# Attention with heads of 32: maxima four tiles ahead in place of eight, the shift turned later, joined loads, another order of set-up

**Trace summary.** How to read it: one execution, slowest core, us unless ns; L and a number is a source line. 1 busy time by engine, 2 the same in 40 slices (tenths; PEclk the granted TensorE clock), 3 DMA queues, 4 the chain that set the end, 5 groups by cost and what they waited for, 6 DMA issues and landing times. The chain is left out here.

```text
span 4889.4 us, 74839 instructions
## 1 busy us (share of the span) xinstructions
PE 4336.1 (89%) x27888; PEld 2741.4 (56%) x27888; DVE 2996.7 (61%) x4451; ACT 2392.3 (49%) x3721; POOL 2015.5 (41%) x1795
## 2 busy tenths in 40 slices
PE   8998799987998699986998799999999688898987
PEld 7887444435886444435887577777777532333332
DVE  2113477744555577744553588888888568677772
ACT  2112377762322377762222588888888432333222
POOL 2112577764443577764443320101000266566662
PEclk9999799998999899998999899999999897998988
DMA  5442433312222433312222311112010310111111
GB/s 213 162 151 108 131 93 105 104 37 98 93 91 68 126 102 105 97 44 93 92 94 74 125 37 44 35 33 62 26 32 26 117 43 26 35 54 42 61 35 52
DMA packets 214446, 387.10 MB, mean 79 GB/s; under 512 B 34704, under 2 KB 78608, under 8 KB 206896
## 3 DMA queue, kind: packets, MB, share of 16 engines
q1 hardware_dynamic: 214064, 381.88, 24.4%
HBM read 278.99 MB, written 102.76 MB: 78 GB/s over the span
## 5 line engine op out<-in xcount | busy, mean ns | idle before, releaser
L740 DVE CUSTOM_DVE_ANT_0 at_unused<-at_score,at_mask 128x1024 f32<-128x1024 f32 x512 | 606.7, 1215 | 293.4 <-PE at_score L566 236.3
L721 ACT ACTIVATE at_probs_t<-at_flat,at_key_bias 128x512 f32<-128x512 f32 x1024 | 648.3, 684 | 266.8 <-PE at_flat L584 252.8
L652 POOL TENSOR_TENSOR at_pair<-at_probs_t 128x512 f32<-128x512 f32 x512 | 641.4, 1285 | 163.0 <-ACT at_probs_t L721 152.2
L1077 DVE CUSTOM_DVE_ANT_0 at_probs<-at_score,at_mask 128x1024 f32<-128x1024 f32 x512 | 617.3, 1220 | 108.5 <-PE at_score L917 82.3
L932 PE MATMUL at_half<-at_ident,at_probs 128*128 128x128 f32 x4096 | 569.4, 283 | 58.3 <-issue 44.0
L1036 ACT ACTIVATE at_probs<-at_probs,at_low 128x1024 f32<-128x1024 f32 x512 | 594.2, 1161 | 0.2 <-DVE at_low L1077 0.2
L932 PEld LDWEIGHTS at_half<-at_ident,at_probs 128*128 128x128 f32 x4096 | 453.4, 144 | 186.2 <-DVE at_probs_t L1067 93.7
L584 PE MATMUL at_flat<-at_q_st,at_k_st 128*128 128x512 f32 x1024 | 423.2, 454 | 31.3 <-ACT at_probs_t L721 17.9
L2298 POOL TENSOR_TENSOR mix_y<-mix_r_t,mix_state 128x512 f32<-128x512 f32 x256 | 328.1, 1286 | 248.2 <-DVE mix_state L2465 199.2
L1032 ACT COPY at_probs_t<-at_half 128x512 f32<-128x512 f32 x608 | 347.8, 589 | 166.5 <-PE at_half L932 159.6
L584 PEld LDWEIGHTS at_flat<-at_q_st,at_k_st 128*128 128x128 f32 x1024 | 173.3, 188 | 380.6 <-ACT at_probs_t L721 225.9
(11 more groups left out here) (298 smaller groups left out, 8420.4 us busy)
## 6 DMA issues: line engine op xcount, KB each, us to landing
at_k_st<-spill_k SPq DMA_DIRECT2D x384, 128.0 KB, 2.6
at_q_st<-spill_q SPq DMA_DIRECT2D x576, 64.0 KB, 2.3
ff_w_fc<-in_w_fc SPq DMA_DIRECT2D x128, 256.0 KB, 2.7
ff_w_pr<-in_w_pr SPq DMA_DIRECT2D x128, 256.0 KB, 3.0
mix_w_big<-in_m_big SPq DMA_DIRECT2D x31, 1024.0 KB, 4.8
spill_k<-kv_k_hi SPq DMA_DIRECT2D x72, 256.0 KB, 2.0
spill_k<-kv_k_lo SPq DMA_DIRECT2D x72, 256.0 KB, 2.3
spill_v<-kv_v_st SPq DMA_DIRECT2D x72, 256.0 KB, 2.0
```

Of the source, the lines that this page charges most:

```text
L652: last = pool.tensor_tensor(pair[(4 * n + kp) % 3][:, j, :], probs_t[2 * kp % 4][:, j, :], probs_t[(2 * kp + 1) % 4][:, j, :], ALU.add)
L721: act.activation(probs_t[k % 4][:, j, :], flat[j % 2][:, :], ACT.Exp, bias=key_bias[:, col:col + 1], scale=-1.0).then_inc(s_exp, 1)
L740: dve.tensor_tensor_reduce(out=unused[t % 2][:, :], in0=buffer(n, t)[:, :], in1=mask[b % 2][:, :], scale=1.0, scalar=3.0e38, op0=ALU.add, ...
L1077: dve.tensor_tensor_reduce(out=probs[t % RING][:, :], in0=score[:, t % 2, :], in1=mask[b % 2][:, t // HPG, :], scale=1.0, scalar=3.0e38, o ...
```

**Starting point.**

| what | us |
| --- | --- |
| median of 3 runs (lowest to highest) | 4888.9 (4885.88 to 4891.43) |
| profiled execution / its span | 4891.4 / 4889.4 |
| first layer: first transfer issued / first flat product starts | 521.31 / 574.20 |
| starts of the first flat product of steps 0 to 7 of one unit, then of the next unit's step 0 | 767.94, 771.29, 775.52, 778.88, 783.10, 787.57, 791.82, 796.04, 800.27 |
| GpSimd in that unit, pairs of weights (L652) | 774.62 to 779.62, 782.15 to 787.15 |
| PE busy / DVE busy / ACT busy, whole span | 4336.1 / 2996.7 / 2392.3 |

**Reference program.**

```python
q = (x @ q_w + q_b).reshape(B, LQ, H, HD).transpose(0, 2, 1, 3)
k = (encoder_hidden_states @ k_w + k_b).reshape(B, LK, H, HD).transpose(0, 2, 1, 3)
v = (encoder_hidden_states @ v_w + v_b).reshape(B, LK, H, HD).transpose(0, 2, 1, 3)
scale = 1.0 / np.sqrt(HD).astype(np.float32)
scores = jnp.einsum('bhqd,bhkd->bhqk', q, k) * scale
mask = encoder_attention_mask[:, None, None, :]
scores = jnp.where(mask, scores, jnp.finfo(scores.dtype).min)
attn = jax.nn.softmax(scores, axis=-1)
out = jnp.einsum('bhqk,bhkd->bhqd', attn, v)
```

**Modification.** Score tiles run four ahead of the step loop in place of eight, so in steps 0 to 5 TensorE does tiles 4 to 15 of the next unit and in steps 6 and 7 tiles 0 to 3 of the one after. The shift is turned and placed at the end of step 6 in place of 4; the reciprocals stay in steps 4 and 5, one behind each tile's extreme. The 24 loads of a unit's queries and keys become 12 of the same bytes in all. At the start VectorE sets the ones of the first key buffer, GpSimd prepares the first buffer and the mask before the other two buffers, and TensorE waits for the constants only ahead of the first turn.

```diff
-    LOADS = 24 * 16
+    LOADS = 12 * 16
-    AHEAD = 8
+    AHEAD = 4
+    TURN = (TILES - AHEAD) // 2
...
+        def tiles_of(n, k):
+            first = TILES * (n + 1) + AHEAD + 2 * k
+            return [t for t in (first, first + 1) if t < TILES * UNITS]
...
-                for j in range(HPG):
-                    others = [x for x in range(4) if x != j]
-                    of = slice(32 * j, 32 * j + 32)
-                    for at, hl in zip(others, (0, 1, 0)):
-                        sp.dma_start(q_st[n % 3][32 * at:32 * at + 32, j, :].bitcast(F32), spill["q"][b, hl, P * g:P * g + P][of]).then_inc(s_in[n % 3], 16)
-                    for at, hl in zip(others, (0, 0, 1)):
-                        sp.dma_start(k_st[n % 3][32 * at:32 * at + 32, j, :].bitcast(F32), spill["k"][lay, b, g, hl][of]).then_inc(s_in[n % 3], 16)
+                for at, first, end, q_part, k_part in ((0, 1, 4, 0, 0), (1, 0, 1, 0, 0), (1, 2, 4, 1, 0), (2, 0, 2, 1, 0), (2, 3, 4, 0, 1), (3, 0, 3, 0, 1)):
+                    rows, of = slice(32 * at, 32 * at + 32), slice(32 * first, 32 * end)
+                    sp.dma_start(q_st[n % 3][rows, first:end, :].bitcast(F32),
+                                 spill["q"][b, q_part, P * g:P * g + P][of].rearrange("(j r) t -> r j t", r=32)).then_inc(s_in[n % 3], 16)
+                    sp.dma_start(k_st[n % 3][rows, first:end, :].bitcast(F32),
+                                 spill["k"][lay, b, g, k_part][of].rearrange("(j r) t -> r j t", r=32)).then_inc(s_in[n % 3], 16)
...
-            pe.wait_ge(s_const, 48)
-            pe.wait_ge(s_ident, 1)
             for t in range(TILES):
                 scores(0, t)
             scores(1, 0)
             scores(1, 1)
+            pe.wait_ge(s_ident, 1)
             turn_shift(0)
...
-                    if k == 4 and n + 1 < UNITS:
+                    if k == TURN and n + 1 < UNITS:
                         turn_shift(n + 1)
...
-            for i in range(3):
-                pool.wait_ge(s_init, 2 + i)
-                if i:
-                    pool.wait_ge(s_zero, i)
+            pool.wait_ge(s_init, 2)
+            clear(0)
+            pool.wait_ge(s_zero, 1)
+            convert_mask(0)
+            pool.wait_ge(s_const, 48)
+            pool.tensor_scalar(key_bias[:, :], key_u8[:, :], MASKED, -MASKED, ALU.mult, ALU.add).then_inc(s_key, 1)
+            pool.wait_ge(s_key, 1)
+            for i in range(1, 3):
...
-            convert_mask(0)
-            pool.wait_ge(s_const, 48)
-            pool.tensor_scalar(key_bias[:, :], key_u8[:, :], MASKED, -MASKED, ALU.mult, ALU.add).then_inc(s_key, 1)
...
+            for j in range(HPG):
+                dve.memset(k_st[0][32 * j:32 * j + 32, j, :].bitcast(F32), 1.0).then_inc(s_ones0, 1)
...
-                    ahead, t = divmod(TILES * (n + 1) + AHEAD + 2 * k, TILES)
-                    if ahead < UNITS:
-                        maxima(ahead, t)
-                    if n and k in (4, 5):
-                        reciprocal(n - 1, 2 * (k - 4))
-                    if ahead < UNITS:
-                        maxima(ahead, t + 1)
-                    if n and k in (4, 5):
+                    for i, t in enumerate(tiles_of(n, k)):
+                        maxima(*divmod(t, TILES))
+                        if n and k in (4, 5):
+                            reciprocal(n - 1, 2 * (k - 4) + i)
+                    if n and k in (4, 5) and not tiles_of(n, k):
+                        reciprocal(n - 1, 2 * (k - 4))
                         reciprocal(n - 1, 2 * (k - 4) + 1)
```

More of the change, by code:

```diff
@@ L488, in attend @@
         s_v = [sem(f"v_loaded{i}") for i in range(2)]
+        s_ones0 = sem("first_k_ones_set")
         s_init, s_zero, s_ident = sem("constants_set"), sem("rows_cleared"), sem("ident_rounded")
@@ L558, in scores @@
                     pe.wait_ge(s_zero, n + 1)
+                    if n == 0:
+                        pe.wait_ge(s_ones0, HPG)
                 if n and t == 3:
@@ L618, in _ @@
                             weights(n, k, j)
-                        if j == 1 and ahead < UNITS:
-                            scores(ahead, t)
-                            scores(ahead, t + 1)
-                    if k == 4 and n + 1 < UNITS:
+                        if j == 1:
+                            for t in tiles_of(n, k):
+                                scores(*divmod(t, TILES))
+                    if k == TURN and n + 1 < UNITS:
                         turn_shift(n + 1)
@@ L663, in _ @@
             pool.memset(shift[:, :, :, :].bitcast(F32), 0.0).then_inc(s_init, 1)
-            for i in range(3):
-                pool.wait_ge(s_init, 2 + i)
-                if i:
-                    pool.wait_ge(s_zero, i)
+            pool.wait_ge(s_init, 2)
[6 more added lines that the diff above has]
+            for i in range(1, 3):
+                if i == 2:
+                    pool.wait_ge(s_zero, 2)
                 for j in range(HPG):
@@ L670, in _ @@
                 last.then_inc(s_init, 1)
-                pool.wait_ge(s_init, 3 + i)
+                pool.wait_ge(s_init, 2 + i)
                 clear(i)
             pool.wait_ge(s_zero, 3)
-            convert_mask(0)
-            pool.wait_ge(s_const, 48)
-            pool.tensor_scalar(key_bias[:, :], key_u8[:, :], MASKED, -MASKED, ALU.mult, ALU.add).then_inc(s_key, 1)
             convert_mask(1)
```

**Forecast.** TensorE's order of work was taken to bound the attention in mid-stage. Over two layers 28 us saved against about 12 lost made 16 us less: 4873 us, 8 in 10 between 4850 and 4898.

**After the run.** Run time stayed within half a per cent, up by 0.28%.

The changed kernel takes 4903.9 us (median of 8 runs, 4901.21 to 4921.01) against 4892.6 us (8 runs, 4885.88 to 4901.33): ratio 1.0028, 95% interval [1.0015, 1.0041]. It is slower, by about 11 us. In the profiled executions the span went from 4889.4 to 4905.8 us.

The account below looks back on a forecast made before the run.

Parts of the forecast that it names:

- the excess of a unit: Mid-stage units' time over their steps' 32.33 us: 2.45 us in place of 2.0, about 12 us lost over two layers.
- The sum: Whole kernel: 28 us saved over two layers against about 12 lost in mid units, 16 us less.
- The start: Start of each layer: first extreme near 531 in place of 541.74, about 10.7 us a layer gained.
- Four tiles fewer before the first flat product: Start of each layer: fewer score tiles ahead save 5.1 us, 1.27 each.
- The placing: Mid-stage, 2.38 us: hidden behind step 6's value product and sum, taking away most of step 5's 0.9 us.
- The way named to the slower side: Shift behind GpSimd's additions at 2.2 us, 3.5 us excess a unit, 40 lost against 28 gained, 4901 us; slower 0.15.
- the main line of the forecast: At the turn: GpSimd should be idle, the shift costs 0.5 us, VectorE ends about 11.0 us into step 4.

**Why the prediction was wrong.**

- **The outcome and its main cause.** Faster was forecast, 4873 us; the kernel got slower, 4903.9 us against 4892.6. The main cause is the longer wait of TensorE for VectorE ahead of the turn of the shift (TensorE's transposing of a unit's row extremes), which now has VectorE's reciprocals in front of it, together with what followed it in 16 of 26 mid units (units 1 to 13 of the 16 of each layer): TensorE's granted clock fell from 1.00 to 0.50 and the unit took 34.3 us in place of 32.7. With TensorE kept busy during that wait by four useless products the clock fell in none of the 26, and the kernel took 4883.3 us, a ratio of 0.9987 [0.9977, 0.9996] to the kernel before; that time lies inside the forecast's range of 4850 to 4898. With the reciprocals cut to 8 columns in 128 the wait fell from 1.3 us to 0.2 or 0.3, the clock fell in no mid unit, and the kernel took 4835.2 us.
- **The step that failed.** The forecast said the excess of a unit (its time over steps of 3.36 and 4.22 us) would go from 2.0 to 2.45 us, "13 units in two layers lose about 12 us". As a wait this was right: the turn was forecast about 11.0 us into step 4 and came 10.9 us in, and a unit whose clock stayed up took 32.73 us, 2.4 over. The sum priced the wait alone and put what TensorE's clock does behind it at nothing, without a reason; in 16 of the 26 units the clock fell. Twelve microseconds were forecast, 35.3 measured: about 10 for the wait, about 26 for the clock. In the kernel before, the clock fell behind none of the 26 turns, where TensorE waited 0.5 us; it fell once inside the loops, in the last unit but one of the second layer, behind a wait of 1.69 us for ScalarE.
- **The start was over-sized.** A gain of 10.7 us a layer up to VectorE's first row extreme was forecast, because 12 issues end sooner than 24 and one set-up of GpSimd, in place of three, stands ahead of the mask; it was 4.2 and 5.4 us. In the first layer the 12 joined loads were all issued within 6 us of the first, but the last landed 14.2 us behind the first issue, where the 24 had landed in 13.3 (second layer: 13.3 and 13.7), and the mask stood behind them. With the 24 loads put back into the changed kernel the first extreme came 16.47 and 15.73 us behind the first load, nearly as with 12 (16.19 and 14.99; 20.4 before the change). So GpSimd's new order of set-up brought the gain. The start had been taken for bound by issuing; the transfers themselves needed the time. Four tiles fewer before the first flat product were put at 5.1 us a layer; the way from the first extreme to it shortened by 5.9 and 3.4. (In the second layer the granted clock on that way was 0.8 before the change and 0.50 after it; what that cost was not measured apart.) In all the start gained 18.9 us, where 31.6 were forecast, and the order alone, without the new loads and set-up, took 4913.7 us.
- **The placing was right.** ScalarE's placing of the turned shift (2.38 us) was to be hidden behind step 6's value product and sum, and it is: in mid units no tile waits for it any more, step 5 takes 3.4 us in place of 4.25, and step 7, which has a sum, 4.2 to 4.3 us.
- **The way named to the slower side** was 4901 us, close to the measured time, but by another mechanism: the shift's two operations standing behind GpSimd's additions for 2.2 us. They took 0.18 and 0.19 us with GpSimd idle, as the main line of the forecast had it. The number fits by chance.
- **The sum.** Forecast were 28 us saved (the start, less about 4 given back in the last units) and 12 lost. In the profiled layers 18.9 us were gained at the start, 35.3 lost in the mid units and 1.0 gained in the other units: 15.4 lost in all, of the 16.4 by which the span grew.

**What to carry to other kernels.**

A wait on TensorE can cost more than its length, as the wait of 1.3 us did here with about 1.6 us more in 16 of 26 units: look at the granted clock in the stretch behind it, and compare the same unit where the clock stayed up. When a step is moved later to hide what follows it, list what the other engines must finish first in their order at the new place; here 3.8 us of reciprocals stood there, and without most of that time a unit took 31.2 us in place of 32.7. Before joining loads, compare landings and not issues: here the issues ended 5 us sooner and the data came no sooner.

**What the runs showed of the hardware that was not expected.**

- A wait of 1.3 us for VectorE was followed by half the clock in 16 of 26 units and by none of it in the other 10, with equal work around them (1.29 us and fallen, 1.30 us and not; TensorE busy 0.71 and 0.70 of the 2 us ahead of the turn). With TensorE busy in that time it fell in none of 26. The units come in series, three to five slow and then three quick, also with the old loads and the old set-up put back; why was not tested. The Trainium skill, "TensorE: Matmul & The Clock Gate", section "HAM oscillation — how this bites in real kernels", tells of a loop that loses its clock anew behind every wait and pays each time; this trace agrees in kind, but with a far shorter wait than the transfer waits of that example, and with only some of the units paying.
- Loads joined to as much as 384 KB did not bring a unit's 2.25 MB sooner than loads of 64 and 128 KB (14.2 us against 13.3 in the first layer, 13.3 against 13.7 in the second). From 521 to 545 us the packets' time filled 99.6% of the 16 engines' time in place of 66.3%, for 198 GB/s in place of 188. The Trainium skill, "DMA: Bandwidth & Descriptors", section "Bandwidth", asks for transfers batched to 1 MiB and more; at the sizes joined here no gain of that kind shows.
- This one the forecast had expected: in mid-stage VectorE's second shift operation, on 16 columns, took 1.22 us beside GpSimd's additions before the change and 0.19 us after it with GpSimd idle. The Trainium skill, "Advanced Engine Details and Errata", section "VectorE Performance Modes", says that VectorE's second port is shared with GpSimd and that GpSimd's instructions and VectorE's two-port ones can block each other; the two durations fit that, though no run here shows which ports this operation uses.
